# First stage's half passes: packed numbers in registers, the result's store at the head of the step, all loads of x from GpSimd's queue

## The chip, the core and the metric

The kernel runs on one core of a Trainium2 chip. The core has TensorE (PE in the profile; its weight loads are PEld), VectorE (DVE), ScalarE (ACT) and GpSimd (POOL), and SyncE (SP), which only issues transfers. Each engine works through its own list of instructions in order; semaphores tie the lists together. The metric is the device time of one execution in microseconds (us).

## The reference, cut to what matters

```python
def cond(x, weight, adapter_ids):              # x (32, 64, 1024), weight (8, 1024, 1024)
    w = weight[adapter_ids]                    # one expert out of 8 for each of the 32 sequences
    return einsum('bsi,boi->bso', x, w)

x = x + attention(cond(x, L0_cond_weight, itok_B_3_7), ...)
x = x + ffn(cond2(x, ...), ...)
```

The change is in the first line's product alone: each sequence of 64 rows is multiplied by the 1024x1024 matrix of its own expert. Everything after it (q, k, v, attention, the output projection, the two layers with adapters) is as before.

## The kernel before, in words

The 2048 rows of x are 16 tiles of 128 rows, two sequences to a tile (`NT = 16`). The first stage, the product with the experts, runs in 8 **half passes** (`PASSES`): pass n takes quarter n // 2 of the output columns and half n % 2 of the 1024 inputs. A pass has 16 **steps**, one for each tile, 128 steps in all (`STEPS`); `place(i)` gives quarter, half, tile and the tile's parity u of step i. I number the passes 0 to 7. In the odd ones (second halves) a result is finished and stored.

In step i TensorE runs, in this order (L667 to L686): `turn_x(i + 2)` turns the half tile of x that is needed two steps later (passes 0 and 1 alone); every fourth step loads a word with the numbers of 8 experts into a register (L677); then 8 products for the first sequence and 8 for the second (L664, `expert_products`), with one or two blocks of the next pass's weights turned between (L643, `turn_block`); in an odd pass `turn_c(i - 2)` turns a finished result (L653). The operands are split into a high and a low part, so ScalarE and VectorE follow each of these: ScalarE's `x_hi`, `block_hi`, `low_half` (L972) and `copy_c` (L939), VectorE's `x_lo` (L1169), `block_lo` (L1157) and `add_halves` (L1186). In an odd pass GpSimd adds the first half's part to the second's (L1432, `add_parts`).

In passes 0 and 1 x comes from the input (`load_x`, L388) into `x_in`, a ring of three half tiles, is turned, and the turned half tile is stored to `xT_d` (`store_xT`, L394) out of `x_tr`, another ring of three. In passes 2 to 7 the turned half tiles are read back into `x_tr` (`load_xT`, L403). A slot of `x_in` is free when `turn_x` has read it, three half tiles earlier; a slot of `x_tr` when `x_lo` has, three steps earlier. `cT_sb` has two slots for results, so `copy_c(i)` waits until the store of result i - 2 has landed (`store_c`, L409).

All of these transfers are issued by SP, in the order that its `step` gives, and each one waits on SP for what it needs while the ones behind it wait too:

```python
if i + 3 < 2 * NT:
    load_x(i + 3)
if i + 2 < 2 * NT:
    store_xT(i + 2)
if 2 * NT <= i + 5 < STEPS:
    load_xT(i + 5)
for g in wc_blocks(i):
    load_block(g + RAW_SLOTS)
if i >= 3 and place(i - 3)[1]:
    store_c(i - 3)
```

`load_block` (L381) brings a block of weights of 128x512 numbers for a ring of six slots, after TensorE has turned the block that was there.

Of the kernel before, what the change touches and what calls it, by code (L numbers as in the profile page):

```python
# [33 lines left out]
def adaln_attention_ffn(nc, x, ids_expert, ids_lora, w_cond, w_qkv, q_w, q_b, k_w, k_b, w_out,  # L34
                        w_base, b_base, lora_a, lora_b, w_ffn, b_ffn, ffn_a, ffn_b, gate_w, gate_b, out):
    B, S, D = x.shape
    E = w_cond.shape[0]
    KC = D // P
    NT = B * S // P
# [5 lines left out]
    HC = KC // 2  # L45
    PASSES = 2 * QUARTERS
    STEPS = PASSES * NT
    PACK = 8
# [24 lines left out]
    x_halves = x.rearrange("b s d -> (b s) d").rearrange("(t p) (h i) -> t h p i", p=P, h=2)  # L73
# [6 lines left out]
    def dram(name, chunked):  # L80
        return nc.dram_tensor(name, (NT, P, KC, P) if chunked else (NT, P, D), F32).ap()

    xT_d = dram("xT_d", True)
# [7 lines left out]
    with ExitStack() as ctx:  # L91
        def sb(name, shape, dt=F32, scope=ctx):
            return scope.enter_context(nc.sbuf_tensor(name, shape, dt))

        def sem(name):
            return ctx.enter_context(nc.semaphore(name))
# [7 lines left out]
        ids_pack = sb("ids_pack", [1, B // PACK], I32)  # L104
# [16 lines left out]
        x_in = sb("x_in", [P, 3, HC, P], F32, cond)  # L121
        over_act = sb("over_act", [P, 5 * D - 3 * HC * P], F32, cond)
        x_tr = sb("x_tr", [P, 3, HC, P], F32, cond)
# [63 lines left out]
        def bank(name):  # L187
# [11 lines left out]
        x_loaded, xT_stored, xT_loaded = ([sem(f"{n}{r}") for r in range(3)] for n in ("x_loaded", "xT_stored", "xT_loaded"))  # L199
        x_turned = sem("x_turned")  # L200
# [3 lines left out]
        xs_hi_ready, xs_lo_ready, cpair_done, c_low_ready, c_summed = (  # L204
            sem(n) for n in ("xs_hi_ready", "xs_lo_ready", "cpair_done", "c_low_ready", "c_summed"))
# [37 lines left out]
        def over_steps(main, tail):  # L243

            for i in range(STEPS):
                main(i)
                if i >= 2 and place(i - 2)[1]:
                    tail(i - 2)

        def place(i):  # L250

            n, t = divmod(i, NT)
            return n // 2, n % 2, t, t % 2

        def c_tiles(i):

            q, _, t, _ = place(i)
            return PAIRS * q + t // 2

        def wc_blocks(i):  # L260

            n, t = divmod(i, NT)
            if t >= NT - 2:
                return ()
            first = NT * (n + 1) + (2 * t if t < 2 else t + 2)
            return (first, first + 1) if t < 2 else (first,)
# [98 lines left out]
        def _(sp):  # L365
# [7 lines left out]
            def load_block(g):  # L373

                if g >= NT * (PASSES + 1):
                    return
                n, b = divmod(g, NT)
                if g >= RAW_SLOTS:
                    sp.wait_ge(wc_turned, g - RAW_SLOTS + 1)
                rows = wq_rows[b // 2, b % 2, :, :] if n == PASSES else wc_rows[n // 2, n % 2, b // OB, b % OB, :, :]  # L380
                sp.dma_start(wc_raw[:, g % RAW_SLOTS, :, :].rearrange("p k n -> p (k n)"), rows).then_inc(wc_loaded[g % RAW_SLOTS], 16)  # L381

            def load_x(i):

                if i >= 3:
                    sp.wait_ge(x_turned, i - 2)
                _, h, t, _ = place(i)
                sp.dma_start(x_in[:, i % 3, :, :].rearrange("p k n -> p (k n)"), x_halves[t, h, :, :]).then_inc(x_loaded[i % 3], 16)  # L388

            def store_xT(i):  # L390

                _, h, t, u = place(i)
                sp.wait_ge(x_copied[u], i // 2 + 1)
                sp.dma_start(xT_d[t, :, HC * h:HC * (h + 1), :], x_tr[:, i % 3, :, :]).then_inc(xT_stored[i % 3], 16)  # L394

            def load_xT(i):

                if i < 2 * NT + 3:
                    for r in range(3):
                        sp.wait_ge(xT_stored[r], 16 * ((i - 1 - r) // 3 if i - 3 < 2 * NT else 0))  # L400
                sp.wait_ge(xs_lo_ready, i - 2)
                _, h, t, _ = place(i)
                sp.dma_start(x_tr[:, i % 3, :, :], xT_d[t, :, HC * h:HC * (h + 1), :]).then_inc(xT_loaded[i % 3], 16)  # L403

            def store_c(i):

                q, _, t, u = place(i)
                sp.wait_ge(cT_ready[u], c_tiles(i) + 2)
                sp.dma_start(cT_d[t, :, OB * q:OB * q + OB, :], cT_sb[:, u, :, :]).then_inc(cT_stored[u], 16)  # L409

            def step(i):

                if i + 3 < 2 * NT:
                    load_x(i + 3)
                if i + 2 < 2 * NT:
                    store_xT(i + 2)
                if 2 * NT <= i + 5 < STEPS:
                    load_xT(i + 5)
                for g in wc_blocks(i):
                    load_block(g + RAW_SLOTS)  # L420
                if i >= 3 and place(i - 3)[1]:
                    store_c(i - 3)
                if i == STEPS - NT:
                    load_w(K, 0)
                if i == STEPS - 8:
                    for w in range(2):
                        load_act(Q, w, 0, w)

            def load_w(p, b):

                if not (p == K and isinstance(b, int) and b == 0):
                    sp.wait_ge(w_turned[1], blocks(p, b))
                if isinstance(b, int) and b == KC:
                    sp.dma_start(w_raw[0:MAXR, :], ffn_a).then_inc(w_loaded, 16)
                    sp.dma_start(w_raw[MAXR:AG, :], gate_w).then_inc(w_loaded, 16)
                elif p == O:
                    for g in range(4):
                        src = w_out.rearrange("n (c g d) -> n g c d", g=4, d=DH)[bass.ds(b * P, P), g, :, :]
                        sp.dma_start(w_raw[:, g * KC * DH:(g + 1) * KC * DH].rearrange("p (c d) -> p c d", d=DH), src).then_inc(w_loaded, 16)
                else:  # L440
                    sp.dma_start(w_raw[:, :], w_rows[p][bass.ds(b * P, P), :]).then_inc(w_loaded, 16)
# [152 lines left out]

            for g in range(RAW_SLOTS):
                load_block(g)
                if g % 2:
                    load_x(g // 2)
            for g in range(RAW_SLOTS, NT + RAW_SLOTS):
                load_block(g)  # L600
            for i in range(2):
# [18 lines left out]
        def _(pe):  # L620
# [5 lines left out]
            def turn_x(i):  # L626

                u = i % 2
                pe.wait_ge(x_loaded[i % 3], 16 * (i // 3 + 1))
                if i >= 2:  # L630
                    pe.wait_ge(xs_lo_ready, i - 1)
                    pe.wait_ge(x_copied[u], i // 2)
                for k in range(HC):
                    last = nc.tensor.transpose(xps[2 + u][:, k * P:(k + 1) * P], x_in[:, i % 3, k, :], ident[:, :])
                last.then_inc(x_turned, 1)

            def turn_block(g):

                pe.wait_ge(wc_loaded[g % RAW_SLOTS], 16 * (g // RAW_SLOTS + 1))
                if g >= 3:  # L640
                    pe.wait_ge(wc_lo_ready, g - 2)
                for k in range(HC):
                    last = nc.tensor.transpose(wc_bank(g)[:, k * P:(k + 1) * P], wc_raw[:, g % RAW_SLOTS, k, :], ident[:, :])  # L643
                last.then_inc(wc_turned, 1)
# [25 lines left out]
            def step(i):  # L670

                nonlocal packed
                if i + 2 < 2 * NT:
                    turn_x(i + 2)
                if 2 * i % PACK == 0:
                    n = 2 * i % B // PACK
                    packed = pe.value_load(ids_pack[0:1, n:n + 1], min_val=0, max_val=E ** PACK - 1)  # L677
                if i % NT == 0:
                    pe.wait_ge(wc_lo_ready, i + NT)
                pe.wait_ge(xs_hi_ready, i + 1)  # L680
                pe.wait_ge(xs_lo_ready, i + 1)
                late = wc_blocks(i)
                for s in range(2):
                    expert_products(i, s, packed)
                    if s < len(late):
                        turn_block(late[s])  # L686

            packed = None
            pe.wait_ge(ids_packed, PACK)
            for g in range(NT):  # L690
                turn_block(g)
                if g in (NT // 2, NT // 2 + 2):
                    turn_x((g - NT // 2) // 2)
# [716 lines left out]
        def _(pool):  # L1410
# [15 lines left out]
            def add_parts(i):  # L1426

                q, h, t, u = place(i)
                if not h:
                    return  # L1430
                pool.wait_ge(c_summed, 2 * i + 2)
                nc.gpsimd.tensor_tensor(c_sum[:, u, :], c_sum[:, u, :], c_part[:, t, :], ALU.add).then_inc(c_ready[u], 1)  # L1432

            over_steps(add_parts, nothing)

            def split_act(p, i, u):
                pool.wait_ge(act_hi_ready[u], uses(p, i) + 1)
# [87 lines left out]
```

## Time and profile before

| | us |
|---|---|
| time, median of 3 runs | 1755.73 (1753.89 to 1755.95) |
| the profiled execution: its own time | 1753.57 |
| its span, first to last instruction | 1751.8 |
| TensorE busy over the span | 1680.9 (96%) |
| pass 0 / 1, from the pass's first product to the next pass's | 62.17 / 61.77 |
| pass 2 / 4 / 6 | 43.78 / 43.19 / 43.77 |
| pass 3 / 5 / 7 | 46.52 / 51.90 / 48.39 |

The profile is of one execution. Its time is 1.8 us more than its span. The first product starts at 26.80 us, the last of pass 7 ends at 428.29 us; what follows is not touched by the change.

### The profile page before, as it was taken

Reading aid. Unit: us, or ns where it says so; the run is one execution under the profiler, and the core shown is the slowest. Engines: PE = TensorE matmul, PEld = TensorE weight load, DVE = VectorE, ACT = ScalarE, POOL = GpSimd, SP = SyncE. Lnnn points to the kernel's source line nnn. Section 1 sums busy time; section 2 is a strip of 40 time slices with the busy share of each in tenths; the row PEclk is TensorE's granted clock in tenths of the full one; section 3 lists DMA queues with packets and bytes.
Section 4 is the critical chain, followed back from the end, with each engine's and each line's share of the span. In section 5 each row is a group of like instructions: output and inputs, shape, how many; then the busy total and the mean of one; then the engine's idle time right before and its main releaser. Section 6 shows DMA issues by size and latency. Waiting matters only on the chain.

```text
span 1751.8 us, 35199 instructions
## 1 busy us (share of the span) xinstructions
PE 1680.9 (96%) x12506; PEld 1489.5 (85%) x12506; DVE 843.3 (48%) x1650; ACT 666.7 (38%) x1276; POOL 371.7 (21%) x266
## 2 busy tenths in 40 slices
PE   6889999898999999999999999999999999999999
PEld 5778999798888888888777888888888999999998
DVE  5666777685333333333676777731111332333332
ACT  4566666665243424343555545521212112111110
POOL 0011111102211132124233333321212221111110
PEclk9999999999999999999999999999999999999999
DMA  7676575664232223232533433333435555333331
GB/s 234 211 231 220 199 224 193 198 215 134 100 109 106 107 98 113 102 114 91 169 108 108 154 109 120 133 125 141 159 128 142 131 143 103 99 118 92 108 118 51
DMA packets 176067, 243.46 MB, mean 139 GB/s; under 512 B 86492, under 2 KB 102876, under 8 KB 175460
## 3 DMA queue, kind: packets, MB, share of 16 engines
q1 hardware_dynamic: 175972, 242.15, 43.7%
q8 instruction: 65, 1.06, 0.2%
q14 instruction: 30, 0.25, 0.0%
HBM read 178.90 MB, written 63.20 MB: 138 GB/s over the span
## 4 chain that ended last, share of the span: by engine, by line
PE 85%; DMA 8%; ACT 2%; issue 2%; SPq 1%; DVE 1%; ACTq 0%; DVEq 0%
PE acc L803 54%; PE acc L664 9%; PE wps L803 6%; DMA x_in<-in_x 4%; DMA cT_d<-cT_sb 4%; PE xps L919 2%; PE xps L788 2%; PE xps L902 2%; PE xps L777 2%; PE xps L733 2%; PE wps L708 2%; PE xps L643 2%; DMA wc_raw<-in_L_cond_weight 1%; DVE x_st L1169 1%; ACT x_st L960 1%
## 5 line engine op out<-in xcount | busy, mean ns | idle before, releaser
L803 PE MATMUL acc<-w_hi,act_hi 128*128 128x512 f32 (+1 forms) x1280 | 498.8, 390 | 2.3 <-DVE c_sum L1186 1.4
L803 PE MATMUL acc<-w_lo,act_hi 128*128 128x512 f32 (+1 forms) x1280 | 488.4, 382 | 0.0
L803 PE MATMUL acc<-w_hi,act_lo 128*128 128x512 f32 (+1 forms) x1280 | 488.2, 381 | 0.0
L1438 POOL TENSOR_TENSOR act_lo<-act_raw,act_hi 128x1024 fp32r<-128x1024 f32 x91 | 229.6, 2523 | 774.8 <-ACT act_hi L1004 774.8
L664 PE MATMUL acc<-wc,x_st 128*128 x2048 | 312.0, 298 | 15.6 <-issue 6.3
L664 PEld LDWEIGHTS acc<-wc,x_st 128*128 128x128 f32 x2048 | 270.4, 191 | 26.9 <-issue 22.8
L803 PEld LDWEIGHTS acc<-w_hi,act_hi 128*128 128x128 f32 x1280 | 240.7, 188 | 49.6 <-issue 4.8
L803 PEld LDWEIGHTS acc<-w_hi,act_lo 128*128 128x128 f32 x1280 | 240.7, 188 | 45.6
L803 PEld LDWEIGHTS acc<-w_lo,act_hi 128*128 128x128 f32 x1280 | 241.2, 188 | 42.0
L1272 DVE TENSOR_SCALAR nat<-acc 128x512 f32<-128x512 f32 x64 | 44.3, 692 | 246.6 <-PE acc L803 246.6
L1432 POOL TENSOR_TENSOR c_sum<-c_sum,c_part 128x256 f32<-128x256 f32 x64 | 55.8, 872 | 372.5 <-DVE c_sum L1186 372.5
L1004 ACT ACTIVATE act_hi<-act_raw 128x1024 fp32r<-128x1024 f32 x92 | 98.4, 1070 | 67.1 <-PE wps L877 67.1
L1468 POOL TENSOR_TENSOR nat<-nat,smax 128x512 f32<-128x512 f32 x64 | 66.8, 1044 | 197.5 <-DVE smax L1238 197.5
L1049 ACT ACTIVATE std_rstd<-mean_var,eps_col 128x1 f32<-128x1 f32 x32 | 9.4, 295 | 253.3 <-DVE mean_var L1279 253.3
L1302 DVE TENSOR_TENSOR nat<-acc,aux 128x512 f32<-128x512 f32 x32 | 22.0, 691 | 154.4 <-DMA aux<-in_x 105.6
L972 ACT ACTIVATE c_low<-acc 64x512 f32<-64x512 f32 x128 | 76.1, 594 | 45.6 <-PE acc L664 44.6
L1100 ACT ACTIVATE tr_sb<-xps,ln_cols 128x128 f32<-128x128 f32 x256 | 92.5, 472 | 0.1
L1169 DVE TENSOR_TENSOR x_st<-x_tr,x_st 128x512 fp32r<-128x512 f32 x96 | 67.7, 705 | 42.0 <-ACT x_st L960 39.9
L1029 ACT ACTIVATE nat<-nat 128x512 f32<-128x512 f32 x64 | 40.2, 628 | 82.7 <-POOL nat L1468 82.2
L643 PE MATMUL xps<-ident,wc_raw 128*128 128x128 f32 x384 | 61.3, 285 | 10.3 <-DMA wc_raw<-in_L_cond_weight 9.8
L1236 DVE TENSOR_TENSOR nat<-xps,alibi 128x512 f32<-128x512 f32 x64 | 43.7, 683 | 50.7 <-PE xps L777 50.7
L1157 DVE TENSOR_TENSOR wc<-xps,wc 128x512 fp32r<-128x512 f32 x86 | 59.0, 689 | 18.7 <-ACT wc L947 17.0
(152 smaller groups left out, 2401.5 us busy)
## 6 DMA issues: line engine op xcount, KB each, us to landing
wc_raw<-in_L_cond_weight SPq DMA_DIRECT2D x128, 256.0 KB, 3.8
x_tr<-xT_d SPq DMA_DIRECT2D x96, 256.0 KB, 3.2
act_raw<-cT_d SPq DMA_DIRECT2D x48, 512.0 KB, 3.9
gl_st<-g_d SPq DMA_DIRECT2D x64, 136.5 KB, 2.8
x_in<-in_x SPq DMA_DIRECT2D x32, 256.0 KB, 4.0
xT_d<-x_tr SPq DMA_DIRECT2D x32, 256.0 KB, 2.5
cT_d<-cT_sb SPq DMA_DIRECT2D x64, 128.0 KB, 3.4
w_raw<-in_L_attn_w_qkv SPq DMA_DIRECT2D x16, 512.0 KB
```

Of the source, the lines that this page charges most:

```text
L643: last = nc.tensor.transpose(wc_bank(g)[:, k * P:(k + 1) * P], wc_raw[:, g % RAW_SLOTS, k, :], ident[:, :])
L664: last = nc.tensor.matmul(acc[u][:, s * QO:(s + 1) * QO], x_st[:, i % 3, k, s, :, :].rearrange("p a n -> p (a n)"), wc[h][:, bass.ds(e, 1) ...
L803: last = nc.tensor.matmul(dst, a[:, u, k, :], w[:, k, cols], start=(k == 0 and n == 0), stop=(close and k == KC - 1 and n == 2))
L972: nc.scalar.activation(c_low[:, :], acc[u][S:P, :], ACT.Copy).then_inc(c_low_ready, 1)
L1004: nc.scalar.activation(act_hi[:, u, :, :], act_raw[:, u, :, :], ACT.Copy).then_inc(act_hi_ready[u], 1)
L1100: last = nc.scalar.activation(tr_sb[:, u, k, :], xps[2 * u + k // 4][:, k % 4 * P:(k % 4 + 1) * P], ACT.Identity, scale=ln_cols[:, 2 * p, ...
L1157: nc.vector.tensor_tensor(lo, wc_bank(g)[:, :].rearrange("p (k n) -> p k n", k=HC), hi.bitcast(F32), ALU.subtract).then_inc(wc_lo_ready, 1)
L1169: nc.vector.tensor_tensor(x_st[:, i % 3, :, :, 1, :], src, x_st[:, i % 3, :, :, 0, :].bitcast(F32), ALU.subtract).then_inc(xs_lo_ready, 1)
L1272: nc.vector.tensor_scalar(nat[:, u, c * 512:(c + 1) * 512], acc[c][:, :], CLIP, -CLIP, ALU.min, ALU.max).then_inc(acc_free[c], 1)
L1432: nc.gpsimd.tensor_tensor(c_sum[:, u, :], c_sum[:, u, :], c_part[:, t, :], ALU.add).then_inc(c_ready[u], 1)
L1438: nc.gpsimd.tensor_tensor(act_lo[:, u, :, :], act_raw[:, u, :, :], act_hi[:, u, :, :].bitcast(F32), ALU.subtract).then_inc(act_lo_ready[u], 1)
L1468: nc.gpsimd.tensor_tensor(part, part, smax[:, 8 * g:8 * g + 8].unsqueeze(2).to_broadcast([P, 8, S]), ALU.subtract).then_inc(shifted, 1)
```

## The change

The four packed words are loaded into four registers of TensorE at its start (`packs`); every fourth step moves one of them to the register `word`, in place of a load from memory. On SP, `store_c(i - 3)` goes from the end of the step to its head, and `load_x` and `load_xT` leave SP. GpSimd issues them: four `load_x` after its first memsets, then in each of its steps `load_x(i + 4)` or `load_xT(i + 5)`, then `add_parts(i)`. The first `load_xT` calls wait for the stores of all half tiles up to i - 3.

```diff
-            def load_x(i):
-                if i >= 3:
-                    sp.wait_ge(x_turned, i - 2)
-                _, h, t, _ = place(i)
-                sp.dma_start(x_in[:, i % 3, :, :].rearrange("p k n -> p (k n)"), x_halves[t, h, :, :]).then_inc(x_loaded[i % 3], 16)
...
-            def load_xT(i):
-                if i < 2 * NT + 3:
-                    for r in range(3):
-                        sp.wait_ge(xT_stored[r], 16 * ((i - 1 - r) // 3 if i - 3 < 2 * NT else 0))
-                sp.wait_ge(xs_lo_ready, i - 2)
-                _, h, t, _ = place(i)
-                sp.dma_start(x_tr[:, i % 3, :, :], xT_d[t, :, HC * h:HC * (h + 1), :]).then_inc(xT_loaded[i % 3], 16)
...
             def step(i):
-                if i + 3 < 2 * NT:
-                    load_x(i + 3)
+                if i >= 3 and place(i - 3)[1]:
+                    store_c(i - 3)
                 if i + 2 < 2 * NT:
                     store_xT(i + 2)
-                if 2 * NT <= i + 5 < STEPS:
-                    load_xT(i + 5)
                 for g in wc_blocks(i):
                     load_block(g + RAW_SLOTS)
-                if i >= 3 and place(i - 3)[1]:
-                    store_c(i - 3)
...
             for g in range(RAW_SLOTS):
                 load_block(g)
-                if g % 2:
-                    load_x(g // 2)
...
                 if 2 * i % PACK == 0:
-                    n = 2 * i % B // PACK
-                    packed = pe.value_load(ids_pack[0:1, n:n + 1], min_val=0, max_val=E ** PACK - 1)
+                    pe.reg_mov(word, packs[2 * i % B // PACK])
+                    packed = pe.snap(word, min_val=0, max_val=E ** PACK - 1)
...
             packed = None
+            word = pe.alloc_register("word")
             pe.wait_ge(ids_packed, PACK)
+            packs = [pe.value_load(ids_pack[0:1, n:n + 1], min_val=0, max_val=E ** PACK - 1) for n in range(B // PACK)]
...
-            over_steps(add_parts, nothing)
+            def load_x(i):
+                if i >= 3:
+                    pool.wait_ge(x_turned, i - 2)
+                _, h, t, _ = place(i)
+                pool.dma_start(x_in[:, i % 3, :, :].rearrange("p k n -> p (k n)"), x_halves[t, h, :, :]).then_inc(x_loaded[i % 3], 16)
+
+            def load_xT(i):
+                if i < 2 * NT + 3:
+                    for r in range(3):
+                        pool.wait_ge(xT_stored[r], 16 * len(range(r, i - 2, 3)))
+                pool.wait_ge(xs_lo_ready, i - 2)
+                _, h, t, _ = place(i)
+                pool.dma_start(x_tr[:, i % 3, :, :], xT_d[t, :, HC * h:HC * (h + 1), :]).then_inc(xT_loaded[i % 3], 16)
+
+            def step(i):
+                if i + 4 < 2 * NT:
+                    load_x(i + 4)
+                if 2 * NT <= i + 5 < STEPS:
+                    load_xT(i + 5)
+                add_parts(i)
+
+            for i in range(4):
+                load_x(i)
+            over_steps(step, nothing)
```

On SP in pass 1 a step held a store of a result (`cT_d`), a load of x, a store of turned x (`xT_d`) and a load of weights, before:

```order
L409 DMA cT_d<-cT_sb 128x256 [waits cT_ready0]
L388 DMA x_in<-in_x 128x512 [waits x_turned]
L394 DMA xT_d<-x_tr 128x512 [waits x_copied0]
L381 DMA wc_raw<-in_L_cond_weight 128x512 [waits wc_turned]
L409 DMA cT_d<-cT_sb 128x256 [waits cT_ready1]
```

and in the changed kernel, at the same place (its L393, L387 and L381 are the same three functions):

```order
L393 DMA cT_d<-cT_sb 128x256 [waits cT_ready0]
L387 DMA xT_d<-x_tr 128x512 [waits x_copied1]
L381 DMA wc_raw<-in_L_cond_weight 128x512 [waits wc_turned]
L393 DMA cT_d<-cT_sb 128x256 [waits cT_ready1]
L387 DMA xT_d<-x_tr 128x512 [waits x_copied0]
```

The load of x is gone from between them, and the store of a result stands ahead of its step's other transfers instead of behind them; in passes 2 to 7 the load of turned x is gone in the same way.

GpSimd's list in the changed kernel, from the last of its masks on, through pass 0 and into pass 1 (before, the 64 additions stood there one behind the other):

```order
L1403 AFFINE_SELECT seq_mask<-seq_mask 32x128 [waits mask_ready]
L1419 DMA x_in<-in_x 128x512 x3
L1419 DMA x_in<-in_x 128x512 [waits x_turned] x18
L1412 TENSOR_TENSOR c_sum<-c_sum,c_part 128x256 [waits c_summed]
L1419 DMA x_in<-in_x 128x512 [waits x_turned]
```

In pass 0 there is no addition, so loads stand directly behind each other; in pass 1 each load stands behind the addition of the step before, and so does each load of turned x in passes 3, 5 and 7.

On TensorE, at a step whose number is a multiple of four, before:

```order
L664 MATMUL acc<-wc,x_st 128x256
L634 MATMUL xps<-ident,x_in 128x128 x4
L677 TENSOR_LOAD ids_pack
L677 ISA x2
L664 ISA
```

and in the changed kernel:

```order
L642 MATMUL acc<-wc,x_st 128x256
L612 MATMUL xps<-ident,x_in 128x128 x4
L654 ISA
L642 ISA
L642 MATMUL acc<-wc,x_st 128x256
```

A load and two instructions of the sequencer became one instruction of the sequencer; four loads stand ahead of TensorE's first block.

## Rows read from the trace of the kernel before

**Rows 1.** Windows: length, busy PE, PEld, DVE, ACT, POOL; clock, DMA share, GB/s.
```profile
26.80:88.97 62.17, 50.06 (x385) 46.82 (x385) 39.30 (x71) 31.59 (x56) 0.00 (x0) 0.97 0.66 216
88.97:150.74 61.77, 51.96 (x400) 48.60 (x401) 38.96 (x72) 36.15 (x69) 11.50 (x15) 0.97 0.70 229
150.74:194.52 43.78, 41.43 (x324) 39.90 (x325) 34.68 (x66) 28.33 (x52) 1.27 (x1) 1.00 0.62 205
194.52:241.04 46.52, 44.00 (x348) 41.97 (x349) 33.55 (x65) 31.33 (x61) 12.11 (x15) 1.00 0.65 216
241.04:284.23 43.19, 41.32 (x325) 39.92 (x325) 34.73 (x66) 28.38 (x52) 0.73 (x1) 1.00 0.64 208
284.23:336.13 51.90, 44.97 (x348) 42.04 (x349) 33.58 (x65) 31.33 (x61) 13.60 (x15) 1.00 0.62 194
336.13:379.90 43.77, 41.63 (x325) 39.99 (x325) 35.02 (x66) 28.39 (x52) 0.73 (x1) 1.00 0.62 206
379.90:428.29 48.39, 44.78 (x348) 43.18 (x348) 34.08 (x63) 30.97 (x59) 14.49 (x15) 0.96 0.56 188
```

**Rows 2.** Waits in pass 0: us in total, times, longest.
```profile
PE xps L634 <- DMA x_in<-in_x: 10.5, 10, 2.5
```

**Rows 3.** Waits over passes 0 to 7.
```profile
ACT cT_sb L939 <- DMA cT_d<-cT_sb: 41.8, 31, 3.3
```

**Rows 4.** Chain that ended last, in pass 1: start us, us, what.
```profile
107.06 0.45 SPq L409
...
107.56 4.62 DMA x_in<-in_x
```

**Rows 5.** Source L388, the loads of x.
```profile
DMA to landing us min/median/max: 3.1/4.0/6.7
```

**Rows 6.** Timeline of TensorE, one step of pass 0: start us, us, what, count.
```profile
63.55 1.20 PE L664 MATMUL acc<-wc,x_st 128*128 x8
...
66.33 0.84 PE L664 MATMUL acc<-wc,x_st 128*128 x5
```

**Rows 7.** Timelines of PE, DVE and POOL in pass 1.
```profile
106.37 1.20 PE L664 MATMUL acc<-wc,x_st 128*128 x8
...
108.55 0.66 PE L634 MATMUL xps<-ident,x_in 128*128 128x128 f32 x4 [0.76 <-DMA x_in<-in_x]
...
110.36 1.20 PE L664 MATMUL acc<-wc,x_st 128*128 x8
...
108.23 0.86 DVE L1186 TENSOR_TENSOR c_sum<-acc,c_low 64x256 f32<-64x256 f32 x2 [0.26 <-ACT c_low L972]
...
109.18 0.74 POOL L1432 TENSOR_TENSOR c_sum<-c_sum,c_part 128x256 f32<-128x256 f32 x1 [2.67 <-DVE c_sum L1186]
```

**Rows 8.** Timeline of TensorE in pass 2, the turned blocks of three steps.
```profile
179.46 0.60 PE L643 MATMUL xps<-ident,wc_raw 128*128 128x128 f32 x4
...
181.98 0.60 PE L643 MATMUL xps<-ident,wc_raw 128*128 128x128 f32 x4
...
185.14 0.60 PE L643 MATMUL wps<-ident,wc_raw 128*128 128x128 f32 x4
```

**Rows 9.** Source L677, the load of a packed word: duration ns min/median/max.
```profile
L677 PEldq TENSOR_LOAD <-ids_pack x32: 296/301/568, 24.8 to 415.8; - x32
```

**Rows 10.** Timelines of ACT and SP in pass 5.
```profile
301.09 0.38 ACT L939 ACTIVATE cT_sb<-wps 128x256 f32<-128x256 f32 x1 [2.19 <-DMA cT_d<-cT_sb]
...
306.95 0.38 ACT L939 ACTIVATE cT_sb<-wps 128x256 f32<-128x256 f32 x1 [1.70 <-DMA cT_d<-cT_sb]
...
302.75 0.32 SPq L403 DMA_DIRECT2D x_tr<-xT_d  x1
...
303.58 0.43 SPq L409 DMA_DIRECT2D cT_d<-cT_sb  x1
```

**Rows 11.** Source L1173, and a group of the page: ns of VectorE's copies and subtractions.
```profile
L1173 DVE COPY x_tr<-xps x16: 679/681/682, 22.3 to 142.9; 128x512 f32<-128x512 f32 x16
...
L1169 DVE TENSOR_TENSOR x_st<-x_tr,x_st 128x512 fp32r<-128x512 f32 x96 | 67.7, 705 | 42.0 <-ACT x_st L960 39.9
```

## The prediction

> **What bounds the kernel now.** I read the windows of the eight passes first, because the change touches nothing else. Their lengths tell three stories [rows 1]: passes 2, 4 and 6 take 43.2 to 43.8 us, and passes 3, 5 and 7, which do little more on TensorE, take 46.5, 51.9 and 48.4; passes 0 and 1 take 62 us each. All eight make 401.5 us. TensorE is busy 41.4 of 43.8 us in pass 2, but 50.1 of 62.2 in pass 0, where its granted clock also averages 0.97, so part of that busy time ran at the lower of its two levels (1.2 and 2.4 GHz) behind the pauses. VectorE (39.3 us in pass 0) and the transfers (share 0.66) are below TensorE everywhere. So TensorE waits, in a different place in each kind of pass, and I looked for who ends each wait.
>
> Passes 0 and 1 wait for x: in pass 0 TensorE stands still 10.5 us in 10 turns of x until its load lands [rows 2]. The chain shows why the load is late [rows 4]: in pass 1 SP issues it directly behind a result's store (at 107.06), although by the code its slot in `x_in` is free two steps earlier, and it lands 4.62 us later, with TensorE waiting. A load takes 3.1 to 6.7 us from issue to landing, 4.0 in the median [rows 5].
>
> Passes 3, 5 and 7 wait for a slot of `cT_sb`: ScalarE stands 41.8 us in 31 waits on the store of the result two steps back [rows 3]. In pass 5 [rows 10] a result is copied at 301.09 (0.38 us), but its store is issued at 303.58, 2.1 us after the copy ended, directly behind a load of turned x (302.75) that SP had to wait for; the store lands at about 306.9, when ScalarE's next copy into that slot can begin. TensorE then waits for that copy.
>
> Passes 2, 4 and 6 have neither wait. Their step is 2.52 us from block to block, and 3.16 us where a packed word is loaded [rows 8].
>
> **The change part by part.** All terms are against the profiled execution's own 1753.57 us.
>
> *Start, +1.0.* GpSimd issues x's first loads while SP begins, and two more half tiles (512 KB) are now loaded before the first product. At the full rate that pass 0 shows, 216 GB/s at a share of 0.66, so 327 GB/s [rows 1], that is 1.6 us of a stretch in which the weights are waited for; SP saves three issues in it. Bounds 0 and 2. The four loads of words at TensorE's start lie before the first block has landed, so nothing.
>
> *Pass 0, -15.7.* A slot of `x_in` is now refilled as soon as it is read: GpSimd has nothing else to do in this pass, and the load of half tile j may go when half tile j - 3 has been turned. That leaves three steps, 8.3 us, for a landing of at most 6.7. So the wait goes. A step without it is 2.78 us in the trace, one with a turn of x and one block [rows 6]. Two steps have a second block and two have none, which cancels, so 16 x 2.78 = 44.5 us. Transfers would then run at 62.17 x 216 / 44.5 = 302 GB/s, near the full rate, so I allow 2 us: 46.5. Bounds: 44.5, and 62.17 - 10.5 = 51.7 if nothing but the counted wait goes.
>
> *Pass 1, -9.6.* Here the change adds a wait. GpSimd's load for step i + 5 stands behind its addition of step i. From the end of step i's products to the end of that addition are 107.57 to 109.92, 2.35 us: ScalarE's `c_low`, VectorE's two halves, GpSimd's addition [rows 7]. Then the load lands after L. Then TensorE turns x and runs a step's products, 108.55 to 111.56, 3.01 us. These three fill three steps, so a step is at least (5.36 + L) / 3. TensorE's own step is 3.1 us (the 3.01 and about 0.13 for the turned result, from the last term below). No transfer is issued by GpSimd in this trace, so L is bounded: 3.1 below, the fastest load of x from SP; 6.7 above, the slowest. I take 4.9, the middle: the load no longer queues behind SP's stores and weights, but what GpSimd's own issue adds is unknown. That gives 3.42 us; 13 such steps and three without a load of x at 2.6 make 52.2. Bounds: 48.8 at TensorE's own pace, 60 with 6.7.
>
> *Loads of words in passes 2, 4 and 6, -6.0.* 12 of the 32. Each costs between the 0.30 us of the load alone [rows 9] and the 0.64 us by which its step is longer [rows 8]; one register move remains, so I take 0.5. Bounds 3.6 and 7.7. In passes 0 and 1 the loads are inside the paces taken above.
>
> *Passes 3, 5 and 7, -14.3.* With the store at the head of the step, nothing that SP waits for stands between the copy and the store but one block of weights. A landing of 3.4 us (303.58 to 306.95) then fits into the two steps of 2.6 less one copy, 4.8 us. An even pass without its four loads of words is 43.6 - 2.0 = 41.6 us, and 15 turned results add at most (46.5 - 43.6) / 15 = 0.2 us each, of which part is pass 3's own waits; I take 0.13: 43.5, three times 130.5 against 146.8 now. I leave 2 us for late stores: -14.3. Bounds -16.3, and -9 if beside 6.0 for the words only 3 us of the waits go. The loads of turned x on GpSimd have until ScalarE reads them, three steps later: about 5.4 us in an even pass, against L = 4.9, and a step more before TensorE notices.
>
> Sum: 1.0 - 15.7 - 9.6 - 6.0 - 14.3 = -44.6, so 1709.0 for the profiled execution. That one lies 2.2 us below the median of the runs, 1755.73; on the median it is **1711**. All bounds on the good side give -54.7 (1701), all on the bad side -23 (1733).
>
> **The rivals.**
>
> *GpSimd's queue is as fast as SP's.* With L up to 4.0, pass 1 runs at TensorE's pace as well, and the loads of x are nowhere waited for: 1700 to 1703. For it: half of the loads of x land in 4.0 us although they are issued behind other transfers. Against it: pass 1's transfers at 48.8 us would need 61.77 x 229 / 48.8 = 290 GB/s, 0.89 of the full rate.
>
> *GpSimd's queue is slow, and pass 1 keeps its wait at another place.* With L from 5.8 to 7.5 pass 1 takes 56 to 63 us, and above 6.5 the passes behind it begin to wait for turned x as well: 1715 to 1745. For it: nothing in the trace shows how long GpSimd takes to issue one transfer. Against: its steps have 0.74 us of other work.
>
> *The landing on GpSimd's queue is over 7.7 us, and the kernel gets slower.* In passes 2 to 7 a slot of `x_tr` is free when VectorE has read it; then the load takes L; then ScalarE (about 0.6) and VectorE (0.7, [rows 11]) read it. These fill three steps, so a step is at least (L + 1.3) / 3, over 96 steps, whose mean now is 277.6 / 96 = 2.89 us. With pass 1 as above, the whole stage takes 120.1 + 36.3 L us, which passes 401.5 at L = 7.7; at 8.5 it is 27 us slower, 1783. The mechanism would be that GpSimd cannot write its transfers out while VectorE works: each unbroken run of VectorE (a subtraction 0.70, a copy or another subtraction 0.68, two halves 0.86) is 2.2 us, so one such run gives L = 7.1 and 1732, two give 9.3 and 1812. Against it: the hold-up would have to meet a whole run nearly every time, and VectorE's copy of 512 numbers takes 681 ns, no less than the 705 ns of its subtraction with two inputs [rows 11], so its copies show no doubled pace.
>
> The Trainium skill warns of just this: "SBUF — State Buffer", section "SBUF: two separate sides", says that a transfer issued from GpSimd is held up while VectorE runs a copy in its two-port mode, and gives 3100 ns for one that takes 620 alone. By its 2.5 us, an estimate on that page's figures, L would be 7.4 and the time about 1743. The copies' 681 ns, which is not the pace of a doubled mode, say that the condition isn't met here.
>
> *Nothing changes.* The waits only move, as where the addition takes the place of SP's order in pass 1 and ScalarE's copies wait for something else. Little speaks for it: passes 0, 2, 4 and 6 have no such substitute.
>
> **How the numbers follow.** The forecast's case (L from 4 to 5.8, 1703 to 1715) has 0.55; the fast queue 0.17; the slow one 0.17; over 7.7 0.08; nothing 0.03. Faster by over 0.2% (3.5 us, about what a measurement of this kernel can tell from no change) are the first three, 0.89; the same 0.03; slower 0.08. The range leaves out the slower case, no change and the slow queue's far end: 1697 to 1738, with 4 us below the sum of the good bounds, since TensorE without pauses may also keep its upper clock level.
>
> **What would show it.** In the profile after: pass 0 near 46 us without a wait of `xps` on `x_in`; pass 1 near 52, and if TensorE still waits there for `x_in`, GpSimd's issue directly behind `c_sum`; the waits of L939 on `cT_d` from 41.8 to under 10 us; steps of 2.5 us where words were loaded; landings of GpSimd's loads of 4 to 6 us. The prediction is wrong if these landings are above 7, if GpSimd's issues themselves take so long that the additions come late (the issue and 0.74 us would have to exceed a step of 2.6), or if passes 3, 5 and 7 stay above 45 us, which would mean that the stores of results are late for another reason than SP's order.

## The result and the profile after

The changed kernel takes 1708.76 us in the median of four runs (1705.69 to 1713.04), the kernel before 1755.84 on the same chip: a ratio of 0.9735, 95% interval 0.9712 to 0.9758, so 47 us or 2.7% less. The profiled execution took 1709.2 us; its span is 1707.5.

The passes of the changed kernel (windows, columns as in [rows 1]):

```profile
28.11:72.88 44.77, 44.77 (x385) 44.65 (x385) 37.97 (x70) 30.93 (x55) 8.08 (x15) 1.00 0.89 295
72.88:130.88 58.00, 50.91 (x403) 49.40 (x401) 39.01 (x72) 36.40 (x69) 17.93 (x30) 0.94 0.74 237
130.88:171.97 41.09, 40.97 (x324) 39.77 (x325) 34.88 (x64) 27.98 (x51) 10.06 (x18) 1.00 0.70 224
171.97:214.65 42.68, 42.66 (x349) 42.06 (x349) 35.48 (x64) 32.53 (x62) 25.44 (x31) 1.00 0.76 234
214.65:255.64 40.99, 40.88 (x325) 39.78 (x325) 34.75 (x64) 28.25 (x52) 9.86 (x18) 1.00 0.69 220
255.64:298.34 42.70, 42.69 (x348) 41.90 (x349) 35.34 (x64) 32.55 (x62) 25.32 (x31) 1.00 0.76 232
298.34:339.49 41.15, 41.03 (x325) 39.89 (x325) 34.81 (x64) 28.27 (x52) 10.01 (x18) 1.00 0.68 222
339.49:381.97 42.48, 42.48 (x348) 41.97 (x348) 34.36 (x63) 32.03 (x60) 22.08 (x27) 1.00 0.68 216
```

In seven of eight passes TensorE is now busy nearly the whole length. Pass 1 is the exception: 50.9 of 58.0 us, at a granted clock of 0.94. The waits of pass 1 say for what (us in total, times, longest):

```profile
PE xps L612 <- DMA x_in<-in_x: 6.6, 4, 3.2
```

and the chain of waits through the longest of the four shows GpSimd's addition and then the load directly behind it, as the prediction had it:

```profile
80.38 0.67 POOL c_sum L1412
81.05 7.24 DMA x_in<-in_x
...
88.33 1.11 PE xps L612 x4
```

Windows around that stop (the clock is the third number from the end):

```profile
79.00:88.00 9.00, 6.13 (x54) 5.89 (x51) 6.80 (x13) 5.54 (x11) 3.69 (x6) 0.96 0.88 287
88.00:94.00 6.00, 5.67 (x27) 5.67 (x28) 1.38 (x2) 1.93 (x4) 0.00 (x0) 0.50 0.53 185
94.00:99.00 5.00, 5.00 (x45) 5.00 (x44) 3.65 (x7) 3.80 (x8) 1.65 (x3) 0.99 0.38 113
```

After 3.2 us of standing still TensorE works for 6 us at 0.50, the lower of its two levels. One late load is paid for twice.

GpSimd's loads of x in pass 1 (duration of the issue in ns, then the landing: min, median, max in us):

```profile
L1419 POOL DMA_DIRECT2D x_in<-in_x x11: 556/556/558, 77.8 to 115.9; - x11
...
DMA to landing us min/median/max: 3.2/4.7/7.2
```

ScalarE's waits for a result's slot, over the eight passes, the row that answers to [rows 3]:

```profile
ACT cT_sb L919 <- DMA cT_d<-cT_sb: 1.5, 2, 1.1
```

And the turned blocks of three steps of pass 2, the same three as in [rows 8], where the last one, with its word, now follows after 2.53 us instead of 3.16:

```profile
157.88 0.60 PE L621 MATMUL xps<-ident,wc_raw 128*128 128x128 f32 x4
...
160.51 0.60 PE L621 MATMUL xps<-ident,wc_raw 128*128 128x128 f32 x4
...
163.04 0.60 PE L621 MATMUL wps<-ident,wc_raw 128*128 128x128 f32 x4
```

### The profile page after: what moved, and what is told of

Its sections match the earlier page's. It is cut to its first block, busy times and chain, and to the rows that moved or that the text cites. A ratio compares the mean times of both kernels' runs of the same rounds, so it can differ in the third digit from the quotient of the medians.

```text
span 1707.5 us, 35146 instructions
## 1 busy us (share of the span) xinstructions
PE 1668.1 (98%) x12506; PEld 1487.8 (87%) x12506; DVE 846.3 (50%) x1650; ACT 669.8 (39%) x1276; POOL 450.0 (26%) x394
## 4 chain that ended last, share of the span: by engine, by line
PE 95%; DMA 2%; ACT 1%; issue 1%; DVE 1%; POOL 0%; SPq 0%; ACTq 0%; DVEq 0%; POOLq 0%
PE acc L783 56%; PE acc L642 14%; PE wps L783 7%; PE xps L899 2%; PE xps L621 2%; PE xps L768 2%; PE xps L882 2%; PE xps L757 2%; PE xps L713 2%; PE wps L688 2%; PE wps L621 1%; DMA x_in<-in_x 1%; PE wps L631 1%; DMA wc_raw<-in_L_cond_weight 1%; PE xps L612 1%
## 5 line engine op out<-in xcount | busy, mean ns | idle before, releaser
L642 PE MATMUL acc<-wc,x_st 128*128 x2048 | 307.9, 297 | 1.5 <-DVE wc L1137 1.1
L1412 POOL TENSOR_TENSOR c_sum<-c_sum,c_part 128x256 f32<-128x256 f32 x64 | 66.2, 1035 | 75.4 <-DVE c_sum L1166 75.3
L1428 POOL DMA_DIRECT2D x_tr<-xT_d x96 | 52.5, 547 | 115.0 <-DVE x_st L1149 107.6
L1216 DVE TENSOR_TENSOR nat<-xps,alibi 128x512 f32<-128x512 f32 x64 | 43.7, 683 | 50.9 <-PE xps L757 50.9
```

The lines of the kernel that those rows point to most:

```text
L642: last = nc.tensor.matmul(acc[u][:, s * QO:(s + 1) * QO], x_st[:, i % 3, k, s, :, :].rearrange("p a n -> p (a n)"), wc[h][:, bass.ds(e, 1) ...
L1428: pool.dma_start(x_tr[:, i % 3, :, :], xT_d[t, :, HC * h:HC * (h + 1), :]).then_inc(xT_loaded[i % 3], 16)
```

## The experiments

Eleven runs. The table holds lengths in us from each profile: the start up to the first product, pass 0, pass 1, the even and the odd passes behind them, and the rest, from the end of pass 7 to the last instruction. The ratio is to the kernel before, on the same chip.

| kernel | start | 0 | 1 | 2, 4, 6 | 3, 5, 7 | rest | ratio, 95% |
|---|---|---|---|---|---|---|---|
| before | 26.80 | 62.17 | 61.77 | 130.73 | 146.82 | 1323.5 | 1 |
| changed | 28.11 | 44.76 | 58.01 | 123.22 | 127.86 | 1325.5 | 0.9735 (0.9712 to 0.9758) |
| words | 27.10 | 62.78 | 61.31 | 127.69 | 144.74 | 1325.9 | 0.9980 (0.9961 to 0.9999) |
| store | 26.43 | 63.56 | 65.16 | 129.81 | 137.69 | 1323.3 | 0.9931 (0.9904 to 0.9958) |
| loads | 28.05 | 45.51 | 57.71 | 132.41 | 136.77 | 1322.8 | 0.9829 (0.9796 to 0.9861) |
| nowords | 29.06 | 45.54 | 61.66 | 129.62 | 134.89 | 1324.1 | 0.9813 (0.9798 to 0.9828) |
| five | 28.73 | 44.75 | 47.80 | 123.14 | 127.89 | 1329.4 | 0.9706 (0.9672 to 0.9740) |
| sp4 | 26.66 | 49.07 | 50.09 | 123.02 | 127.75 | 1329.8 | 0.9710 (0.9694 to 0.9726) |
| ring4 | 27.90 | 46.13 | 55.37 | 123.01 | 128.01 | 1324.3 | 0.9729 (0.9715 to 0.9744) |
| best | 28.55 | 44.77 | 48.02 | 122.99 | 128.08 | 1329.6 | 0.9673 (0.9660 to 0.9686) |
| five_pad | 29.29 | 45.84 | 47.92 | 123.26 | 127.78 | 1323.5 | 0.9700 (0.9677 to 0.9723) |
| five_again | 26.91 | 44.68 | 48.73 | 123.15 | 127.71 | 1332.3 | 0.9698 (0.9675 to 0.9722) |
| words_pad | 27.01 | 62.35 | 62.56 | 125.92 | 143.47 | 1323.0 | 0.9955 (0.9939 to 0.9972) |

**The parts one by one.** Each of the first three is the kernel before with one part of the change.

*words*: the registers alone.

```diff
-                    packed = pe.value_load(ids_pack[0:1, n:n + 1], ...)
+                    pe.reg_mov(word, packs[2 * i % B // PACK])
+                    packed = pe.snap(word, ...)
```

> The kernel before with the packed words in registers alone. Theory (a word's load stops TensorE's sequencer for 0.5 to 0.64 us, and shows where TensorE waits for nothing else): passes 2, 4 and 6 lose 2.0 to 2.6 us each, as in the changed kernel (41.1 there), passes 3, 5 and 7 lose 1 to 2 each because waits for stores swallow part, passes 0 and 1 together under 3 because they wait for x: -9 to -14 us, about 1744. Rival (the register move stops the sequencer as long as the load): within 2 us of 1756.

Measured 1750.82 against 1754.22: 3.4 us, where 9 to 14 were expected. In passes 2, 4 and 6 only 3.0 us came of it. A timeline of pass 6 shows why (start us, us, engine, line; the idle time before, and what ended it, in brackets):

```profile
341.56 0.39 ACT L941 ACTIVATE cT_sb<-wps 128x256 f32<-128x256 f32 x1 [2.35 <-DMA cT_d<-cT_sb]
...
341.84 0.62 ACT L962 ACTIVATE x_st<-x_tr 128x512 fp32r<-128x512 f32 x1
...
342.49 0.69 DVE L1171 TENSOR_TENSOR x_st<-x_tr,x_st 128x512 fp32r<-128x512 f32 x1 [2.29 <-ACT x_st L962]
...
344.87 0.38 PE L664 MATMUL acc<-wc,x_st 128*128 x1 [1.57 <-DVE c_part L1188]
```

The last result of pass 5 is stored late, ScalarE's copy waits for its slot, ScalarE's split of x stands behind that copy, and TensorE waits at the end of the line. The faster steps ran into that wait: at this place TensorE now stands 0.9, 1.1 and 1.6 us in passes 2, 4 and 6, where the kernel before has 0.8, nothing and 0.6, and ScalarE's waits for `cT_d` over the eight passes grew from 41.8 to 46.4 us.

*store*: the store of the result at the head of SP's step.

```diff
+                if i >= 3 and place(i - 3)[1]:
+                    store_c(i - 3)
                 if i + 3 < 2 * NT:
                     load_x(i + 3)
...
-                if i >= 3 and place(i - 3)[1]:
-                    store_c(i - 3)
```

> The kernel before with the store of a result at the head of SP's step alone; all loads of x stay on SP. Theory (the store was late only because it stood last in the step): passes 3, 5 and 7 come to 44.5 to 46 each (their four loads of words remain), so -10 to -13 us there, pass 1 0 to -3, total about 1743. Rival (the store is only on time if SP no longer waits for VectorE in the loads of turned x): waits of ScalarE on the stores stay above 20 us and the gain is under 5.

Measured 1743.64, 12 us by the ratio. The waits for `cT_d` fall to 2.7 us in one wait; passes 3, 5 and 7 give 9.1 us. Pass 1 gets 3.4 longer, against the theory: the loads of x now stand behind the store on SP, and TensorE waits 12.3 us for x in this pass instead of 8.1.

*loads*: all loads of x on GpSimd, the rest as before.

```diff
-                if i + 3 < 2 * NT:
-                    load_x(i + 3)
...
+                if i + 4 < 2 * NT:
+                    load_x(i + 4)
```

> The kernel before with the loads of x on GpSimd alone; words are loaded in the loop, the store stays last in the step. Theory: pass 0 about 46 to 47, pass 1 about 58 to 60, start +1.3; in passes 3, 5 and 7 only a block of weights is still ahead of the store, so about half of their waits go, -5 to -9: total -21 to -27, about 1732. Rival (the stores' waits came from the loads of turned x on SP alone): passes 3, 5 and 7 at 45 to 46 each with hardly a wait on a store, total about -30.

Measured 1723.91, 30 us by the ratio. Passes 3, 5 and 7 give 10.1 us here too, since the loads no longer stand on SP in front of the store. That is as much as the rival says, though half of the waits stayed, as the theory says: `cT_d` still costs ScalarE 19.3 us in 21 waits. So this part and the store's place mostly share one gain: *nowords*, below, has both, and gives 11.9 us in these passes. The three parts by themselves add up to some 45 us, near the 47 of the whole change, but by luck: the odd passes' gain counts twice in it, and most of the words' is missing.

**What the words are worth at the end.** *nowords* is the changed kernel with the words loaded from memory again (the first diff, undone).

> The changed kernel with the words loaded from memory every fourth step again. Theory: a load of a word costs TensorE its whole 0.5 to 0.6 us in a pass in which nothing else is late, and the small gain of the registers alone (3.4 us) comes from ScalarE, which in that kernel stood still for late stores in the same steps; so here 24 loads of passes 2 to 7 cost 12 to 14 us, those of passes 0 and 1 little: 1721 to 1724, passes 2, 4 and 6 at 43.2 to 43.8 us, and 3, 5 and 7 at 44.5 to 45.2. Rival: a load of a word is worth 0.1 us anywhere, as the registers alone suggest: 1711 to 1713.

Measured 1725.42, ratio 0.9813 against 0.9735: 13.7 us. Two passes of it (windows; compare the third and fourth line of the passes above):

```profile
136.26:179.48 43.22, 41.37 (x325) 39.86 (x325) 34.80 (x64) 28.12 (x51) 9.98 (x19) 1.00 0.67 212
179.48:224.63 45.15, 43.35 (x349) 41.91 (x349) 35.25 (x65) 32.48 (x62) 26.00 (x32) 1.00 0.73 224
```

From the table, passes 2 to 7 differ by 13.4 us, 0.56 for each of 24 loads. The same edit is worth 3.4 us where another wait stands behind it and 13.7 us where none does.

**Pass 1: the order on GpSimd.** *five* loads x one step earlier, so that the load for step i + 5 stands behind the addition of step i - 1, not i.

```diff
-                if i + 4 < 2 * NT:
-                    load_x(i + 4)
+                if i + 5 < 2 * NT:
+                    load_x(i + 5)
...
-            for i in range(4):
+            for i in range(5):
                 load_x(i)
```

> The changed kernel with the load of x five steps ahead instead of four, so that in pass 1 it stands ahead of the addition of the step before and not behind it. Theory (pass 1's waits are those of loads that start 2.35 us after a step's products, behind the addition): pass 1 falls from 58 to 49 to 51, no wait of TensorE on x over 1 us, time about 1701. Rival (the 16 DMA engines are too full in pass 1, whichever order): landings grow with the lead, pass 1 stays at 55 or more, time within 3 us of 1709.

Measured 1702.32. Pass 1, and the landings of its loads:

```profile
73.48:121.28 47.80, 47.58 (x403) 46.80 (x402) 38.67 (x72) 36.14 (x69) 17.94 (x30) 1.00 0.86 282
```

```profile
DMA to landing us min/median/max: 2.8/5.4/6.3
```

Pass 1 is 10.2 us shorter, with no wait of TensorE for x, the upper clock throughout and a landing that is no quicker in the median. The transfers were not too slow; they were issued too late.

*ring4* gives `x_in` four slots and leaves the load behind the addition of step i.

```diff
-        x_in = sb("x_in", [P, 3, HC, P], F32, cond)
+        x_in = sb("x_in", [P, 4, HC, P], F32, cond)
...
-                if i >= 3:
-                    pool.wait_ge(x_turned, i - 2)
+                if i >= 4:
+                    pool.wait_ge(x_turned, i - 3)
```

> The changed kernel with four slots of x_in instead of three; the load of half tile i + 5 still stands behind GpSimd's addition of step i. Theory: the addition, not the free slot, is what the load waits for in pass 1, so a fourth slot changes nothing: pass 1 stays at 55 to 60 us with waits of TensorE for x_in, and the time is within 4 us of the changed kernel's 1709. Rival: the slot is what the load waits for; with one more step of room pass 1 falls to 48 to 50 us and the time to 1699 to 1702.

Measured 1709.82. Pass 1 and its waits:

```profile
74.03:129.40 55.37, 49.43 (x403) 48.02 (x402) 39.91 (x72) 36.25 (x69) 17.84 (x30) 0.97 0.79 244
```

```profile
PE xps L613 <- DMA x_in<-in_x: 5.2, 3, 1.9
```

The free slot was not what held the load up: the waits are still there. The 55.4 us are 2.3 below the lowest of the other three profiles with this order (57.7 to 61.7), and the time is that of the changed kernel.

*sp4* issues x from SP, four ahead and first in SP's step; the turned half tiles stay on GpSimd.

```diff
             def step(i):
+                if i + 4 < 2 * NT:
+                    load_x(i + 4)
                 if i >= 3 and place(i - 3)[1]:
                     store_c(i - 3)
```

> The changed kernel, but the loads of x are issued by SP, four ahead, first in SP's step (the turned half tiles stay on GpSimd). Theory: what matters is that the load does not stand behind the addition of the result; on SP it stands behind the block of weights that TensorE turns in the middle of the step before, so it has some 6.5 to 7 us until it is read instead of 3.65. Then pass 1 is 48 to 51 us and pass 0 44.7 to 46, and the time 1699 to 1705. Rival: it is GpSimd's own queue that makes the loads of x early enough, and from SP they are again late behind stores and weights: pass 0 over 50 us, pass 1 55 to 61, the time 1714 to 1725.

Measured 1708.11, above the theory's range. Passes 0 and 1:

```profile
26.66:75.74 49.08, 46.52 (x385) 45.14 (x385) 38.67 (x70) 31.06 (x55) 0.00 (x0) 1.00 0.87 276
75.74:125.82 50.08, 48.18 (x402) 46.96 (x401) 37.76 (x71) 35.48 (x68) 12.74 (x19) 1.00 0.85 271
```

Pass 1 came out as the theory says, with one stop of 1.6 us for x left in it, so no queue of its own is needed there. Pass 0 did not: 49.1 us, with TensorE waiting 2.4 us for x in it. There GpSimd, which has nothing else to do, is the better issuer, by 4.3 us.

**The start.** *best* is *five* with x held back at the start.

```diff
+            pool.wait_ge(wc_turned, 2)
             for i in range(5):
                 load_x(i)
```

> Loads of x five steps ahead and in front of the addition, and GpSimd's first loads held until two blocks of weights have been turned. Theory: the first product came 1.3 us later (28.1 against 26.8 us) because three half tiles of x went ahead of the first blocks of weights, which TensorE needs first; held back, they let the first block land at 7.5 to 8.5 us instead of 10.2, and the first product starts at 26.4 to 27.3 us: 1699 to 1701. Rival: the first half tile is then late for its turn and TensorE waits there instead: the first product at 28 us or later, 1702 to 1704.

Measured 1701.52. The first block was turned at 8.2 us instead of 10.2, yet the first product came at 28.55: TensorE then waited for later blocks. The theory fell. (Against the kernel before this is the lowest ratio measured, 0.9673, below the changed kernel's interval; by the lengths of its passes it owes that to the earlier loads alone.) And *five* itself started at 28.73 in one profile and at 26.91 in the other, so the start of one profile cannot tell a term of 1 us.

**The rest of the program.** The changed kernel's rest is 2.0 us longer, that of *five*, *best* and *sp4* 6 us. In the attention loop, 666 to 713 us behind pass 7, TensorE stops three times for nothing that the profile shows in every one of these kernels with the registers; in those with the words in memory it does not stop there. *five_pad* and *words_pad* put 53 instructions back in front, so that the attention loop's instructions lie where they lay before; *five_again* is *five* once more.

```diff
             pe.wait_ge(ident_ready, 2)
+            for _ in range(106):
+                pe.wait_ge(ident_ready, 2)
```

> The kernel with the loads five ahead, with 106 waits that are already met (53 instructions of TensorE) behind its first wait. The registers shorten TensorE's list by 53 instructions, so that the same instruction of a later stage lies elsewhere in the 16 KB pieces in which its list arrives; these put it back where it lay before. Theory: in the attention loop TensorE then waits nowhere for nothing that the profile shows (2.9 us in 3 waits in the kernel without them, and some 3 us more in a lower clock behind them), so from the end of pass 7 to the last instruction it is 1322 to 1325 us instead of 1329.4, and the time is 1696 to 1698. Rival: these waits come from something else, such as the time at which the stage before ends, or by chance: 1700 to 1704, with 1327 to 1330 behind pass 7.

> The kernel with the registers alone, with the same 53 instructions put back. Theory: what it lost behind pass 7 (1326.0 us to the last instruction against 1323.5 in the kernel before) comes back, so it is 2 to 3 us faster than the registers alone: 5 to 6.5 us below the kernel before, in which the words alone leave 3 to 4. Rival: the place of the instructions is without effect: 3 to 4 us below the kernel before, as the registers alone.

> The kernel with the loads five ahead once more, on the chip of the padded one. Theory: the waits in the attention loop belong to the place of TensorE's instructions and come back: 1327 to 1330 us behind pass 7, and 4 to 6 us more than the padded kernel. Rival: they are chance, and this profile may well show 1323 to 1325 behind pass 7, with the same time as the padded kernel's.

TensorE's waits in 104 us of the attention loop of *five_again* ("issue" is time in which it waited for nothing that the profile shows):

```profile
PE xps L757 <- issue: 2.3, 2, 1.4
...
PE acc L783 <- issue: 0.6, 1, 0.6
```

its window there:

```profile
1001.00:1105.00 104.00, 99.37 (x1237) 80.64 (x1234) 71.03 (x114) 48.30 (x80) 34.94 (x25) 0.93 0.30 108
```

and two products behind the longest of these waits, 0.63 us each at the lower clock, where the usual one takes 0.40:

```profile
1061.81 0.47 PE L757 MATMUL xps<-aux 32*64 32x64 f32 x4 [1.36 <-issue]
...
1062.81 0.63 PE L783 MATMUL acc<-w_lo,act_hi 128*128 128x512 f32 x1
1063.23 0.63 PE L783 MATMUL acc<-w_hi,act_lo 128*128 128x512 f32 x1
```

*five_pad* has none of these waits, and its window is

```profile
1001.00:1105.00 104.00, 101.89 (x1363) 83.35 (x1362) 72.96 (x117) 49.86 (x83) 37.35 (x26) 1.00 0.37 127
```

So these three waits, and the lower clock behind them, belong to the place of the instructions: present in seven profiles of seven with the registers and no padding, in none of the six others. The six have another wait of this kind, of 1.0 to 1.6 us some 440 us behind pass 7, in the same loop, and the seven lack that one: the place decides where TensorE stops. What it costs is mostly the clock. Where that stayed at 0.98 over this part of the loop, in the changed kernel, *words* and *ring4*, the rest is 0.8 to 2.4 us longer; *five_again*, at 0.93, has 1332.3 us against 1323.5 in *five_pad*.

The times say less. *words_pad* is 4.4 us below *words* by their ratios, whose intervals overlap; the rest gives 2.9 of it. *five_pad* at 1699.39 is only 1.5 us below *five_again* at 1700.93, within their intervals, where 4 to 6 were expected: its profile lost 3.5 us at the start and in pass 0, and the profile of *five_again* is of the slowest of its five runs (1697.11 to 1705.28).

The instructions arrive as transfers (a row of the changed kernel's page; packets, MB, share):

```profile
q8 instruction: 65, 1.06, 0.2%
```

That is 16.3 KB a packet. The Trainium skill agrees: "Advanced Engine Details and Errata", section "ISA Cache", gives lines of 16 KB, 256 instructions. In the traces each of the 21 waits, and each of the six near 440 us, ends 1.2 to 1.6 us after a packet of this queue was done, so they go with the arrival of such pieces. Why these pieces came late is not shown.

## Why the prediction came out right, and which step failed

1711 was forecast and 1708.76 measured, but that the sum of -44.6 us lies within 0.3 us of the two profiles' difference is luck, since errors cancel: start, pass 1 and the rest came 8.1 us dearer than forecast, and the other passes 7.9 cheaper. Against the profiles (46.3 us less in start and passes, 2.0 more in the rest):

- *Start*, +1.0 forecast, +1.3 in the profile. Not settled, since one kernel's start varies by 1.8.
- *Pass 0*, -15.7 forecast, -17.4 measured. The mechanism held: steps of 2.78 us, no wait for x at 295 GB/s. The 2 us allowed for crowded transfers were not needed; the 44.5 worked out without them was nearly exact.
- *Pass 1*, -9.6 forecast, -3.8 measured. **This is the step that failed**: the price of a load behind the addition. The place was right (the chain, *five*, *ring4*), and so was the landing in the mean: 4.9 us over the 11 loads. What failed is, first, putting a mean into "a step is at least (5.36 + L) / 3": by the sum's own numbers that leaves 52.2 - 48.8 = 3.4 us for waits, and TensorE waited 6.6 us for x, in four stops. (By its 3.1 us a step the 48.8 would be 48.1.) Three steps at TensorE's own 3.0 us leave 9.0 - 5.36 = 3.64 us for a landing. Ten of the eleven took longer, but a stop gives its length to the loads already under way: the one of 7.2 us stopped TensorE for 3.2, and the next, 5.8 us, was not waited for at all. So the longest of neighbouring landings sets the cost, and a short one gives nothing back. Second, the sum put the lower clock behind a stop at nothing: 2.8 us (5.67 us of work at half speed). The 47.8 us of *five*, 6.6 and 2.8 make 57.2 of the 58.0.
- *Words in passes 2, 4 and 6*, -6.0 forecast, -7.5 measured, not all of it from the words. *nowords*, which differs from the changed kernel in them alone, puts the twelve at 6.4 us (129.62 - 123.22), 0.53 a load, and 0.56 over the 24 of passes 2 to 7: near the 0.5 of the sum, and above the 0.30 of the load's own row [rows 9]. The other 1.1 us is a wait that the prediction denied these passes ("neither wait"): a late store, ScalarE behind it, and TensorE at the end of the line, 0.8 us in pass 2 and 0.6 in pass 6 of the kernel before:

```profile
159.18 0.38 ACT L939 ACTIVATE cT_sb<-wps 128x256 f32<-128x256 f32 x1 [1.54 <-DMA cT_d<-cT_sb]
...
162.51 1.29 PE L664 MATMUL acc<-wc,x_st 128*128 x8 [0.77 <-DVE c_part L1186]
```

  The Trainium skill, "DMA: Bandwidth & Descriptors", section "Latency and other measured facts", gives `tensor_load` a floor of about 600 ns. The price of 0.53 to 0.56 us comes near that, the row of 0.30 does not.
- *Passes 3, 5 and 7*, -14.3 forecast, -19.0 measured. ScalarE's waits went from 41.8 to 1.5 us, so the 2 us left for late stores were too many; a turned result costs 0.1 us ((127.86 - 123.22) / 45), not 0.13; and an even pass, on which the term is built, takes 41.1 us, not 41.6.
- *Behind pass 7*: no term forecast, +2.0 measured. Missed entirely: removing instructions moved the ones behind them, and with them TensorE's stops.

Of the rivals, the slow queue's mark, pass 1 at 56 to 63 us, came true without its cause, since the landings stayed at 4.9 us in the mean and the passes behind waited only 0.9 us for turned x. The fast queue's 1700 to 1703 does not follow from its terms: pass 1 at 48.8 and pass 0 at 44.5 take 5.4 us off 1711, which makes 1705.6. The rival that made the kernel slower needed GpSimd held up by VectorE. GpSimd's issues in pass 1 took 556 to 558 ns, though VectorE was busy 39 of these 58 us, and its landings stayed under 7.7; the longest, 7.2 us, is hardly more than the 6.9 of *sp4*'s loads from SP in that pass. (VectorE's copy at 681 ns is 24 ns below the subtraction's 705, not "no less"; it is no doubled pace either.) So nothing is seen of the hold-up of 2.5 us, an estimate on the figures of the Trainium skill ("SBUF — State Buffer", section "SBUF: two separate sides").

## What to carry to other kernels

Where a transfer must land in time for every step, set the longest landing, not the mean, against the room that a step leaves: what comes early gives nothing back, and price the clock behind a stop as well. Before a load moves to another queue, look at what it will stand behind there, and issue it a step earlier if that wait ends late. Price an edit in the kernel in which it will run: the same edit was worth 3.4 us beside another wait and 13.7 us without it.

## What the runs showed of the hardware that was not expected

TensorE works at 0.50 for 6 us after a stop of 3.2 us, so that eight products take 2.05 us instead of 1.20. Shortening TensorE's list by 53 instructions in front of a loop whose own instructions were unchanged moved TensorE's stops in it, hundreds of microseconds later: one of 1.0 to 1.6 us went, three of 0.6 to 1.4 us came, and all of them end 1.2 to 1.6 us after a packet of instructions was done.
